# Causal mask of the first attention's first four row banks: added in VectorE's maxima instead of by TensorE

### What does this kernel compute?

```
mt = (diff >= 0) & (diff < W) & (kt_pos[:, None, :] >= P)
scores = concatenate([where(mg, sg, neg), where(mt, st, neg)], axis=-1)
attn = softmax(scores, axis=-1)
```

### Which lines change?

For banks 0 to 3, TensorE no longer writes the causal mask into the bank with a product of the identity and `mask_q0` ahead of the four score products; each score product now starts its own accumulation. VectorE adds the mask from the constants `CST` and takes the negated maximum in one instruction per head (128 columns), four per bank, in place of one plain reduction of 512 columns per bank. A small memset precedes them. `mask_q0` is kept one block wide for another product (`S2`), and three copies that filled the rest at the start are gone.

```diff
--- before.py
+++ after.py
@@ -109,7 +109,7 @@
         identb = sb("identb", [P, P], BF16)
 
 
-        MASKS = {"mask_q0": ("causal",) * 4, "mask_k0": ("bandT",) * 2}
+        MASKS = {"mask_q0": ("causal",) * 1, "mask_k0": ("bandT",) * 2}
         masks = {n: sb(n, [P, P * len(MASKS[n])], BF16) for n in MASKS}
 
         mask_last = CST[:, CONST_COLS["band"][0]:CONST_COLS["causal"][1]]
@@ -705,10 +705,16 @@
                 nc.vector.tensor_copy(dst, mrow[MROW:P, :].unsqueeze(1).broadcast_to([32, heads, S]))\
                     .then_inc(copied, 1)
 
-            def row_maxima(j, heads, dst, scores, n, done):
+            def causal_maxima(j, nmax, scores, n):
+
                 dve.wait_ge(scores, n)
-                nc.vector.tensor_reduce(dst, row_ps[:, (j + 1) % 2, :].rearrange("p (h k) -> p h k", h=heads),
-                                        AX.X, ALU.max, negate=True).then_inc(done, 1)
+                nc.vector.memset(fence[:, j:j + 1], 0.0)
+                for u in range(4):
+                    h = 4 * j + u
+                    last = nc.vector.tensor_tensor_reduce(
+                        unused[:, h, 0:P], row_ps[:, (j + 1) % 2, u * P:u * P + P], cst("causal"), -1.0, 3.0e38,
+                        ALU.add, ALU.min, nmax[:, 0, h:h + 1])
+                last.then_inc(max1, 1)
 
             def masked_maxima(j, nmax, scores, n):
 
@@ -787,7 +793,7 @@
                 a, b, c1, c = (t - LAG[x] for x in ("A", "B", "C1", "C"))
                 for j in range(N_SC1):
                     if on("A", t) and j < 4:
-                        row_maxima(j, 4, nmax1[:, 0, 4 * j:4 * j + 4], scores1, N_SC1 * a + j + 1, max1)
+                        causal_maxima(j, nmax1, scores1, N_SC1 * a + j + 1)
                     elif on("A", t):
                         masked_maxima(j, nmax1, scores1, N_SC1 * a + j + 1)
 
@@ -931,11 +937,10 @@
                 else:
                     bank_free(pe, t, ("A2_0", "A2_1")[j])
                 if j < 4:
-                    mm(bank, identb[:], masks["mask_q0"][:], start=True, stop=False)
                     for u in range(4):
                         h = 4 * j + u
                         last = mm(bank[:, u * P:u * P + P], q1[0:MROW, h, 0:P], k1[0:MROW, h, 0:P],
-                                  start=False, stop=(u == 3))
+                                  start=True, stop=True)
                 else:
                     for u in range(2):
                         h = 2 * (j - 4) + u
@@ -1213,7 +1218,7 @@
                     for projection in (Pq, Pk, Pv):
                         for i in range(4):
                             projection(i, first=True)
-                    pe.wait_ge(const_ready, 11)
+                    pe.wait_ge(const_ready, 8)
                     pe.wait_ge(pool_ready, 8)
                 wait_weights(pe, t)
```

### What did one profiled run look like?

One profiled execution on the slowest core, in us unless ns is written; L12 is line 12 of the kernel. 1 busy time (PEld: TensorE's weight loads), 2 busy tenths in 40 slices (PEclk: granted clock), 3 DMA queues, 4 the chain that ended last, 5 costly groups with the idle time before them and its releaser, 6 DMA issues.

```text
span 683.6 us, 17921 instructions
## 1 busy us (share of the span) xinstructions
PE 647.6 (95%) x6141; PEld 462.9 (68%) x6141; DVE 500.3 (73%) x1820; ACT 348.1 (51%) x788; POOL 275.4 (40%) x492
## 2 busy tenths in 40 slices
PE   7899899999999999999999999999999999979785
PEld 5446577777767777677776777677777677757553
DVE  4647587888778787878868787777878787866462
ACT  2134636565554647455563656456464746526431
POOL 3132635444334535434343534334453543424311
PEclk9789999999999999999999999999999999999998
DMA  8851616153341616134151605225161524300000
GB/s 261 229 165 38 195 40 186 40 168 81 93 142 46 184 54 185 39 111 135 50 174 46 192 31 169 78 66 169 49 177 55 154 72 134 100 16 3 16 16 16
DMA packets 46893, 71.38 MB, mean 104 GB/s; under 512 B 3760, under 2 KB 39280, under 8 KB 43760
## 3 DMA queue, kind: packets, MB, share of 16 engines
q1 hardware_dynamic: 46832, 70.67, 35.0%
HBM read 41.30 MB, written 29.36 MB: 103 GB/s over the span
## 4 chain that ended last, share of the span: by engine, by line
PE 76%; DVE 11%; issue 5%; ACT 3%; DMA 2%; POOL 2%; SPq 0%; DVEq 0%; ACTq 0%; POOLq 0%
PE acc L875 8%; PE misc L881 7%; PE misc L875 7%; PE col_ps L1107 4%; PE acc L1135 4%; PE acc L1082 4%; PE row_ps L942 4%; PE misc L1159 3%; PE row_ps L875 2%; PE col_ps L1055 2%; PE row_ps L964 2%; PE misc L889 2%; PE row_ps L1115 2%; PE misc L1013 2%; PE acc L1140 2%
## 5 line engine op out<-in xcount | busy, mean ns | idle before, releaser
L437 POOL TENSOR_TENSOR rstd<-vare,minus_half 128x2 f32<-128x2 f32 (+1 forms) x48 | 38.7, 807 | 187.8 <-DVE nmean L647 147.8
L430 POOL TENSOR_TENSOR parts<-rest,parts 128x512 bf16<-128x512 f32 x32 | 38.0, 1192 | 154.2 <-ACT parts L494 154.2
L720 DVE CUSTOM_DVE_ANT_0 unused<-row_ps,CST 128x256 f32<-128x256 f32 x256 | 92.8, 420 | 8.1 <-issue 7.8
L588 ACT ACTIVATE PT<-col_ps 128x512 f32<-128x512 f32 x128 | 69.8, 601 | 24.6 <-PE col_ps L1109 24.6
L422 POOL TENSOR_SCALAR_AFFINE_SELECT PT<-PT 128x512 f32<-128x512 f32 x128 | 82.0, 641 | 0.0
L875 PE MATMUL acc<-XT,W 128*128 128x256 f32 x256 | 73.2, 395 | 0.1
L753 DVE RECIPROCAL rsum<-acc 128x128 f32<-128x128 f32 (+1 forms) x64 | 36.8, 615 | 31.3 <-PE acc L1082 31.2
L710 DVE TENSOR_REDUCE nmax<-row_ps 128x4 f32<-128x512 f32 x64 | 43.4, 680 | 20.7 <-PE row_ps L937 20.2
L942 PE MATMUL row_ps<-K,Q 96*128 96x256 bf16 x256 | 51.0, 282 | 1.5 <-DVE nmax L720 0.9
L875 PEld LDWEIGHTS acc<-XT,W 128*128 128x128 f32 x256 | 43.4, 191 | 13.3 <-issue 8.6
L588 ACT ACTIVATE PT<-row_ps 128x512 f32<-128x512 f32 x64 | 38.1, 595 | 23.7 <-PE row_ps L1115 23.7
(11 more groups left out here) (167 smaller groups left out, 1721.3 us busy)
## 6 DMA issues: line engine op xcount, KB each, us to landing
stacks_dram<-parts SPq DMA_DIRECT2D x32, 384.0 KB, 4.0
Q<-stacks_dram SPq DMA_DIRECT2D x16, 768.0 KB, 5.7
K<-stacks_dram SPq DMA_DIRECT2D x16, 768.0 KB, 5.6
stacks_dram<-parts SPq DMA_DIRECT2D x32, 256.0 KB, 3.8
XT<-in_xT SPq DMA_DIRECT2D x16, 256.0 KB, 5.6
stacks_dram<-parts SPq DMA_DIRECT2D x32, 128.0 KB, 4.1
XR<-in_x SPq DMA_DIRECT2D x16, 256.0 KB, 2.8
CT<-in_ctxT SPq DMA_DIRECT2D x16, 256.0 KB, 5.5
```

Of the source, the lines that this page charges most:

```text
L430: nc.gpsimd.tensor_tensor(parts[:, i, 2, :, :].rearrange("p m t -> p (m t)"), rest[:, i, :], parts[:, i, 1, :, :].rearrange("p m t -> p (m ...
L437: nc.gpsimd.tensor_tensor(rstd[:, i:i + norms, :], vare[:, i:i + norms, :], minus_half[:, 0:2 * norms].rearrange("p (n q) -> p n q", q=2), ...
L588: nc.scalar.activation(PT1[:, j // 3, j % 3, :], BANKS[COL_BANKS1[j % 3]], ACT.Exp, scale=0.25).then_inc(exp1, 1)
L720: last = nc.vector.tensor_tensor_reduce(unused[:, h, :], row_ps[:, (j + 1) % 2, u * S:u * S + S], mask_last[:], -1.0, 3.0e38, ALU.add, ALU ...
```

### How fast was the old version?

| | |
|---|---|
| median of 3 runs | 685.12 us (683.21 to 687.03) |
| profiled execution | 685.32 us, span in the trace 683.6 us |
| TensorE (PE) busy | 647.6 us, 95% of the span, 6141 matmuls |
| TensorE weight loads (PEld) | 462.9 us, 68% |
| VectorE (DVE) busy | 500.3 us, 73%, 1820 instructions |
| ScalarE (ACT) busy | 348.1 us, 51% |
| GpSimd (POOL) busy | 275.4 us, 40% |
| chain that ended last | PE 76%, DVE 11%, issue 5%, ACT 3%, DMA 2%, POOL 2% |
| mean granted TensorE clock | 0.984 of full speed |

### What was expected?

The prediction took VectorE to set the pace where the change acts: 4 us in about five sequences plus 4 us in ten others, 8 us, less a quarter for slack, gives 6 us slower, 691 us, 8 times in 10 between 685 and 697.

### Did it help?

New time over old: 1.0191, so slower.

The changed kernel takes 698.62 us (median of 4 runs, 697.69 to 699.24) against 685.79 us: ratio 1.0191, interval 1.0158 to 1.0224. Timed again on another occasion it took 698.45 us against 684.85 us, ratio 1.0202 (1.0173 to 1.0232). It is slower by 13 us, more than the forecast of 6 us and outside its range.

The account below looks back on a forecast made before the run.

Parts of the forecast that it names:

- VectorE sets the pace of the row banks, not TensorE: Row banks used in turn: TensorE fills one only after VectorE's maxima of two banks earlier, though TensorE is 95% busy.
- most banks start when VectorE says so: Row-score stage: read from three TensorE waits per sequence, 11 for the plain reduction (9.6 us), 48 for masked ones (13.5 us).
- the 14 us of removed products mostly turn into waiting: TensorE, banks 0 to 3: 64 identity products of 0.23 us removed; where TensorE already waits, saving only lengthens the wait.
- four maxima of 128 columns take 0.80 to 0.85 us: VectorE, each of banks 0 to 3: about 0.20 us per maximum, 0.2 us more per bank than the plain reduction.
- The gross sum of 8 us: VectorE's path through banks 0 to 3: 4 us from about five sequences plus 4 us from about ten others.
- 0.8 us in about five steps that begin late: Sequences where VectorE reaches the first bank 2.67 us late: all four banks on its path, 5 x 0.8 = 4 us.
- 0.4 us in ten others: Other sequences: three banks cost 0.6 us, minus 0.22 us from an earlier first layer norm; together 4 us.
- Taking a quarter off for slack that the rows do not show: Whole sum: 8 us of added time cut to 6 us for slack not shown in the rows.
- The strongest way to the other side: VectorE's extra time hides in idle time, TensorE keeps half of 14 us: 678 us; faster by over 0.5% given 0.13.

### Why the forecast had the direction right and half the size

The change cost 13 us where 6 were forecast. The main cause is VectorE's longer path through banks 0 to 3: with the masked maxima alone, and TensorE's identity products still in place, the kernel took 698.03 us against 685.28 us of the original beside it, 12.8 us more. (With the products gone as well, and the clock kept up, this path costs 8.8 us; see the fourth point.) The other part of the change, TensorE without the products, was worth 2.6 us alone (682.64 us). Below, a step is one turn of the pipeline, numbered by the sequence whose row scores are computed; the loop runs steps 4 to 13, two per pass, so that steps 6, 8, 10 and 12 follow a jump back.

- **That VectorE sets the pace of the row banks, not TensorE** was right where it counts. TensorE's waits for the maxima grew from 24.2 us (9.6, 13.5 and 1.1) to 53.3 us (23.0, 16.6 and 13.7). That most banks start when VectorE says so did not follow from the rows: TensorE waited 62 times for 192 banks before, and 94 times in the changed kernel.
- **That the 14 us of removed products mostly turn into waiting** was right. With the products removed alone TensorE waited 1.64 us ahead of banks 2 and 3 in step 10 instead of 1.13 us.
- **That four maxima of 128 columns take 0.80 to 0.85 us** was right: 0.85 us, against 0.60 to 0.63 us of the plain reduction of 512 columns. The estimate came from two instructions of other widths.
- **The gross sum of 8 us** (0.8 us in about five steps that begin late, 0.4 us in ten others) was close for this path. The original took 684.85 us; the changed kernel beside it, with its waits filled by unused products and its three copies at the start kept, which frees it of the two effects below, took 693.67 us, 8.8 us more, of which the filling itself costs 0.6 us in step 4 (39.59 instead of 38.96 us). That leaves 8.2 us. The two terms missed in size and made up for each other: the traces have four steps behind a jump, not five, and these grew by 0.90 to 1.33 us instead of 0.8 us; the other steps of the loop grew by 0.32 to 0.35 us instead of 0.4 us.
- **Taking a quarter off for slack that the rows do not show** was the first wrong step. There was none: in the second step of a pass VectorE took 0.55 us longer from bank 0 to bank 4 (5.34 instead of 4.79 us), began 0.23 us earlier, and the step grew by 0.32 us (38.71 instead of 38.39 us), all of it. Without the quarter the forecast would have been 693 us.
- **The clock was missing from the sum**, and by the runs made on one chip that is the larger error. In step 10 TensorE waited 2.25 us ahead of banks 2 and 3 instead of 1.13 us, and just behind that the granted clock fell from 2.4 to 1.2 GHz, in three of the four steps behind a jump; stretches of 4 us there have a mean of 0.58 to 0.72. In the kernel that keeps the three copies (next point), unused products in the waits kept the clock at 1.00 there and took the time from 697.21 to 693.67 us: 3.5 us for the clock, about 4 us if the filling's own 0.6 us is counted. The Trainium skill says in "TensorE: Matmul & The Clock Gate", Part 1, that a hardware block sets the clock by how busy the array has been recently; the traces agree (1.00 with the waits filled, 0.50 to 0.74 behind the waits of all four steps without). Both halves of the change work toward it: 1.59 us of waiting with the masked maxima alone, 1.64 us with the products removed alone, 2.25 us with both. In one trace each, the clock in the loop did not fall with the first, fell once with the second and three times with both. These counts vary from execution to execution: with the masked maxima alone the mean clock of a run was 0.985 in two and 0.979 and 0.980 in the other two.
- **The last 1.2 us** went with the three copies that the change drops from VectorE's start, together with three quarters of `mask_q0`. With both kept the kernel took 697.21 us instead of 698.45 us, and once per pass VectorE's adds for the second layer norm (`Y2`) began 2.01 to 2.03 us behind the copy that spreads the maxima over the heads instead of 2.38 us. The delay is shown, in every pass; whether it comes from the place of VectorE's instructions or from that of the tiles is open. The forecast priced the copies at nothing.
- **The strongest way to the other side**, TensorE keeping half of the 14 us (678 us), did not happen; even with the plain maxima, no work added to VectorE, it kept 2.6 us.

The three parts add up in the runs made on one chip: 684.85 us, 693.67 us (VectorE's path, +8.8), 697.21 us (clock, +3.5), 698.45 us (three copies and part of `mask_q0` gone, +1.2). How the last 4.8 us divide is less sure than their sum. With the waits filled and the copies gone the kernel took 697.79 us (four runs, 695.58 to 700.45, beside an original of 685.28 us), hardly less than the 698.45 us unfilled; by that run the clock would be 0.7 us and the copies 4.1 us. In its trace steps 8, 10 and 12 took 41.17 to 41.37 us instead of 42.24 to 42.64 us, but two of its four runs had a mean clock of 0.979 and 0.980. The clock also falls ahead of the loop in some traces, in step 2, which costs 1.2 us there and has nothing to do with the filling. What stays open besides: the granted clock also falls at the end of the steady stretch in every trace, and in some for twice as long (the 1.2 us by which the changed kernel's tail behind step 16 is longer, 75.1 against 73.9 us); the traces with only the masked maxima, with only the products removed and with the waits filled and the copies kept show the longer fall, the original and the changed kernel with its waits filled but the copies gone the shorter, so it was not tied to either half of the change, and its cause was not looked for.

### What carries over to other kernels?

Ask of each pair of engines that hand banks back and forth which one the other waits for, and price a shift of work by that engine's start-to-start times; a busy share of 95% did not make TensorE the pace maker here. When a change lengthens a wait of TensorE inside an otherwise dense stretch, ask for a second price, the clock behind it. Do not take off slack that no row shows, and where a run can be had, fill the wait with unused products to see what the clock costs, with enough runs to see 3 us: four were too few here, five and five on one chip were enough.

### What did the runs show of the hardware?

- VectorE stands still for about 2.6 us after the jump back of the loop (2.67 us before, 2.59 us in the changed kernel, 2.56 us with the products put back), while TensorE passes the same jump without such a gap. It hardly changed though VectorE has 509 instructions more in the changed kernel. The Trainium skill says in "Runtime: NRT & Kernel Launch", Instruction fetch mechanics, that a taken branch whose target has left the instruction memory waits for a fetch; the gap agrees with that, but no run here separates the fetch from anything else at the jump.
- In the kernels without three copies on VectorE ahead of the loop, a delay of 0.35 us appears once per pass (2.38 us instead of 2.03 us from the spread of the maxima to the adds `Y2`), with the same work around it; in those with the copies it does not. The Trainium skill says in the same section of "Runtime: NRT & Kernel Launch" that an engine's instruction memory is refilled in blocks of 256 instructions. The delay could be such a refill, moved by three places; no run here shows the refill, nor tells the place of the instructions from that of the tiles behind `mask_q0`, which is four blocks wide wherever the copies are kept.
- A masked maximum of 128 columns advances VectorE by 0.21 us and one of 256 columns by 0.34 us, so the part that does not depend on the width is near 0.08 us (an estimate from the two), and splitting a reduction by heads pays it four times.
- With the three copies kept, the mean granted clock over a whole run was 0.982 to 0.987 in the five runs with the waits filled and 0.970 to 0.980 in the five without, 3.5 us apart in the median. With the copies gone it was 0.979 to 0.984 in the four runs with the waits filled, so in two of them the clock fell more often than the filling should leave; where, is not on record.
